# A wait on the evicted rows, moved from a group's first maximum to its split

### What is the reference?

```python
scores = jnp.einsum('bqhd,bkhd->bhqk', Q, K) / np.sqrt(HEAD_DIM)
attn = jax.nn.softmax(scores, axis=-1)
attn_out = jnp.einsum('bhqk,bkhd->bqhd', attn, V).reshape(B, N, D_MODEL)
x = x + gate1 * (attn_out @ Wo + bo)
```

### What was edited?

VectorE no longer waits for ROWS of group G - 2 ahead of the two maxima of the first beat of group G. In its place these wait for the split of group G - 2, which VectorE itself has made. The wait for ROWS of group G - 2 stands at the split of group G, behind that split's waits for its own last maxima.

```diff
                     for j in range(HALVES):
                         dve.wait_ge(*read_by_dve(("MAX", G // GROUPS, GROUP_BEATS * (G % GROUPS) + GROUP_BEATS - 1, j)))
+                    if G >= 2:
+                        dve.wait_ge(*read_by_act(("ROWS", G - 2, 0, 0)))
                     settle(dve.tensor_reduce(upper[:, :, 2:4], mx[:, G % 2, 0, :, :, 1].rearrange("p t j a -> p (t j) a").unsqueeze(3), AX_X, ALU.max, negate=True))
...
                     if G >= 2 and m % GROUP_BEATS == 0:
-                        dve.wait_ge(*read_by_act(("ROWS", G - 2, 0, 0)))
+                        dve.wait_ge(max_split, G - 1)
                     dve.wait_ge(max_full, FULL[n])
```

### Where does the old version spend its time?

One profiled execution on the slowest core, in us unless ns is written; L12 is line 12 of the kernel. 1 busy time (PEld: TensorE's weight loads), 2 busy tenths in 40 slices (PEclk: granted clock), 3 DMA queues, 4 the chain that ended last, 5 costly groups with the idle time before them and its releaser, 6 DMA issues.

```text
span 372.0 us, 10413 instructions
## 1 busy us (share of the span) xinstructions
PE 359.6 (97%) x3703; PEld 204.5 (55%) x3704; DVE 324.5 (87%) x769; ACT 315.4 (85%) x632; POOL 186.9 (50%) x290
## 2 busy tenths in 40 slices
PE   8989999999999999899999999999999999999996
PEld 3635445447555555555457455565545564557885
DVE  6399999999998999899999899998899999973672
ACT  5304888999998999879999789999899999998874
POOL 5395999944595045761224880216690102023774
PEclk9999999999999999999999999999999999999999
DMA  7720436310024000014000032000041000000001
GB/s 242 213 50 18 112 102 178 101 59 2 6 54 121 4 1 6 2 47 129 3 0 3 3 96 80 4 2 7 1 121 54 2 4 4 2 4 2 1 3 56
DMA packets 17187, 17.64 MB, mean 47 GB/s; under 512 B 2460, under 2 KB 15454, under 8 KB 17120
## 3 DMA queue, kind: packets, MB, share of 16 engines
q1 hardware_dynamic: 15840, 16.19, 15.5%
q10 hardware_dynamic: 1296, 0.79, 0.9%
HBM read 6.62 MB, written 0.52 MB: 19 GB/s over the span
## 4 chain that ended last, share of the span: by engine, by line
PE 76%; DVE 8%; ACT 5%; issue 4%; POOL 4%; ACTq 1%; DMA 1%; POOLq 0%; DVEq 0%
PE pv_ps L849 22%; PE max_ps L662 14%; PE exp_ps L671 11%; PE max_ps L795 7%; PE exp_ps L782 6%; DVE mx L1149 6%; PE exp_ps L631 4%; ACT probs L974 2%; PE exp_ps L717 2%; PE pv_ps L641 2%; PE max_ps L631 2%; PE max_ps L652 2%; PE exp_ps L834 2%; PE max_ps L753 1%; PE exp_ps L652 1%
## 5 line engine op out<-in xcount | busy, mean ns | idle before, releaser
L1149 DVE TENSOR_REDUCE mx<-max_ps 128x1 f32<-128x512 f32 x384 | 241.1, 682 | 9.5 <-PE max_ps L662 4.9
L974 ACT ACTIVATE probs<-exp_ps 128x512 f32<-128x512 f32 x384 | 200.3, 604 | 17.4 <-PE exp_ps L671 15.8
L662 PE MATMUL max_ps<-k_stack,q_stack 64*128 64x512 bf16 x384 | 111.4, 382 | 4.4 <-issue 1.7
L849 PE MATMUL pv_ps<-probs,v_ones 128*32 128x256 f32 x1536 | 103.2, 385 | 0.1
L671 PE MATMUL exp_ps<-q_stack,k_stack 64*128 64x256 bf16 x768 | 98.6, 272 | 0.2 <-DMA q_stack<-mrows 0.2
L1168 POOL TENSOR_SCALAR var_eps<-mv 128x2 f32<-128x2 f32 (+2 forms) x33 | 6.4, 193 | 138.1 <-DVE mv L1008 137.1
L849 PEld LDWEIGHTS pv_ps<-probs,v_ones 128*32 128x32 f32 x1536 | 43.0, 109 | 31.8 <-issue 9.4
L662 PEld LDWEIGHTS max_ps<-k_stack,q_stack 64*128 64x128 bf16 x384 | 31.9, 93 | 49.2 <-DVE mx L1149 30.1
L671 PEld LDWEIGHTS exp_ps<-q_stack,k_stack 64*128 64x128 bf16 x768 | 42.0, 94 | 28.7 <-ACT probs L974 13.3
L782 PE MATMUL exp_ps<-hT,w 128*128 128x256 f32 x96 | 26.7, 397 | 0.1
L1169 POOL TENSOR_TENSOR rstd<-var_eps,half 128x2 f32<-128x2 f32 (+2 forms) x33 | 23.5, 713 | 2.7
(11 more groups left out here) (129 smaller groups left out, 473.9 us busy)
## 6 DMA issues: line engine op xcount, KB each, us to landing
k_stack<-parts SPq DMA_DIRECT2D x36, 128.0 KB, 2.8
q_stack<-parts SPq DMA_DIRECT2D x30, 128.0 KB
w<-in_w_dram SPq DMA_DIRECT2D x4, 448.0 KB, 3.7
w<-in_w_dram SPq DMA_DIRECT2D x4, 256.0 KB, 2.8
w<-in_ada_dram SPq DMA_DIRECT2D x1, 896.0 KB, 5.0
w<-in_rows_dram SPq DMA_DIRECT2D x1, 832.0 KB, 7.1
q_stack<-mrows SPq DMA_DIRECT2D x48, 4.0 KB
x<-in_x_dram SPq DMA_DIRECT2D x2, 256.0 KB, 3.4
```

Source lines behind the costliest of these rows:

```text
L662: return pe.matmul(max_bank(n), half(q_stack, b, pair, j)[:, t * P:(t + 1) * P], half(k_stack, b, pair, j), start=True, stop=True)
L849: mm = pe.matmul(pv_ps[32 * j:32 * j + 32, cols_of(g // 2)], v_ones[:, b, kt, 4 * g + j, :], probs[:, (4 * i + j) % RING_P, cols_of(of_two ...
L974: act.activation(probs[:, tile % RING_P, :], exp_bank(e), ACT.Exp, scale=SCORE_SCALE[hc // 2 // NB]).then_inc(exp_read, 1)
L1149: dve.tensor_reduce(mx[:, G % 2, 0, t, j, 1, pair % 2:pair % 2 + 1], max_bank(n), AX_X, ALU.max).then_inc(max_read, 1)
```

### What were the times without the change?

| | before |
|---|---|
| median of 3 runs | 374.39 us (373.77 to 376.03) |
| profiled execution, its own time | 373.81 us |
| its span | 372.0 us |
| PE busy | 359.6 us (97%) |
| DVE busy | 324.5 us (87%) |
| ACT busy | 315.4 us (85%) |
| POOL busy | 186.9 us (50%) |
| chain that ended last | PE 76%, DVE 8%, ACT 5%, issue 4%, POOL 4% |

### What was predicted before the run?

VectorE was taken as a co-limit, with TensorE's next score product waiting for a bank. The bound 0.55 + 0.81 + 0.67 = 2.03 us, about three quarters taken: 374.39 - 1.5 = 372.9 us, 8 times in 10 between 371.3 and 374.7 us.

### Did it help?

Faster: a run takes 0.92% less time than it did.

| | before | after |
|---|---|---|
| median of 10 runs each | 374.67 us (373.77 to 376.03) | 371.26 us (370.23 to 373.80) |
| ratio, 95% interval | | 0.9908 [0.9887, 0.9928] |
| profiled execution, its own time | 373.81 us | 371.70 us |
| its span | 372.0 us | 369.9 us |

The two profiled executions differ by only 2.1 us, since that of before was one of its fastest and that of after was slower than its median (0.86 and 0.44 us off their medians).

A forecast was written before the change was run, and what follows sets the result against it.

The forecast's parts named there:

- The main cause: VectorE's first maxima in 4 groups waited 3.2 us in all; the change lets them start once their scores are there.
- The step that failed: Of VectorE's four waits, 3.2 us in all, at most 2.03 us reaches the end; 1.5 us was taken.
- three quarters: Share of the 2.03 us bound taken as gain, 1.5 us, as only half of the one wait followed came through.
- Group 29: Wait of 1.13 us at 209.38; counted 0.55 us, TensorE's own idle time ahead of the released product.
- Group 21: VectorE's wait of 0.81 us ahead of its maximum; counted at most whole, 0.81 us.
- Group 37: VectorE's wait of 0.67 us ahead of its maximum; counted at most whole, 0.67 us.
- Group 17: VectorE's wait of 0.62 us at 127.26 us; counted as nothing, since TensorE has dense work queued.
- The rival that was named: Extra wait exposed at 46 splits, 0.12 us each, 5.5 us: 378.4 us; held unlikely, slower by over 1% 0.06.
- the condition would be long met: At the split, at least eight maxima later, some 5 us, the moved wait was expected to be satisfied.

### Why the gain was twice the forecast

**The main cause, as forecast in kind.** VectorE, which frees TensorE's score banks in order, stood still 3.2 us in four groups (17, 21, 29 and 37) for evicted rows (`mrows`) of an earlier group that the common list of items places behind the maximum that waited for them. Beside 374.63 us for the kernel before, moving the wait in these four groups alone gave 371.64 us (ratio 0.9926 [0.9893, 0.9958]); moving it in the 42 others gave 374.65 us (1.0009 [0.9984, 1.0034]); a third buffer with the wait left in place gave 371.56 us (0.9918 [0.9893, 0.9942]). The rows protect only the split parts, which the split overwrites; the maxima overwrite what VectorE's own earlier split has read. So the wait stood some eight maxima earlier than the data needs.

**The step that failed: how much of the four waits reaches the end.** The forecast allowed 0, 0.81, 0.55 and 0.67 us in groups 17, 21, 29 and 37, called their sum of 2.03 us a bound, and took three quarters of it, 1.5 us. Between the same TensorE products the two traces differ by 0.23, 1.12, 1.03 and 0.79 us, 3.17 in sum, and the medians by 3.4 us (3.0 us with the wait moved in these four groups alone, 3.1 us with the third buffer). So nearly all of the wait arrives at the end. By group:

- Group 29 was put at 0.55 us, the idle time before one product, and the cut to three quarters was drawn from it. These are the weight loads of TensorE in before, from the timeline:

```profile
210.13 0.09 PEld L662 LDWEIGHTS max_ps<-k_stack,q_stack 64*128 64x128 bf16 x1 [0.83 <-DVE mx L1149]
...
210.72 0.09 PEld L662 LDWEIGHTS max_ps<-k_stack,q_stack 64*128 64x128 bf16 x1 [0.27 <-DVE mx L1149]
```

  The same two in after:

```profile
209.35 0.09 PEld L662 LDWEIGHTS max_ps<-k_stack,q_stack 64*128 64x128 bf16 x1
...
209.73 0.09 PEld L662 LDWEIGHTS max_ps<-k_stack,q_stack 64*128 64x128 bf16 x1
```

  One late VectorE stalled two products, 0.83 + 0.27 = 1.10 us by the loads, and 1.03 us came back. The idle time on the product's row hides part of the first stall, since the row of the products ahead of it is drawn beyond the time at which it could start. In after it starts at 209.45, while theirs runs to 209.62 (209.22 + 0.40):

```profile
209.22 0.40 PE L671 MATMUL exp_ps<-q_stack,k_stack 64*128 64x256 bf16 x4
209.45 0.38 PE L662 MATMUL max_ps<-k_stack,q_stack 64*128 64x512 bf16 x1
```

  The Trainium skill, "Perfetto Trace Analysis", section "Tensor Engine Instruction (MATMUL, LD_WEIGHTS)", says that the profiler estimates TensorE's end times rather than observing them; the 0.55 beside 0.83 us for one stall fits that.

- Group 21 was bounded by its own wait, 0.81 us, and gave 1.12. VectorE's queue holds a normalization (`xhat`) behind the maximum, and TensorE waited for that one too. Before, from the timeline:

```profile
154.36 1.07 PE L849 MATMUL pv_ps<-probs,v_ones 128*32 128x256 f32 x16
...
156.57 0.79 DVE L1072 TENSOR_SCALAR xhat<-x,mv,rstd 128x128 f32<-128x128 f32 x1
156.62 0.67 POOL L1197 TENSOR_TENSOR work<-work,parts 128x256 f32<-128x256 f32 x1
...
157.51 0.41 PE L717 MATMUL exp_ps<-ident,xhat 128*128 128x128 f32 x2 [0.41 <-DVE xhat L1072]
```

  After:

```profile
154.79 1.07 PE L849 MATMUL pv_ps<-probs,v_ones 128*32 128x256 f32 x16
...
155.87 0.73 POOL L1187 TENSOR_TENSOR xg<-x,gate_b 128x256 f32<-128x256 f32 x1
156.11 0.56 DVE L1072 TENSOR_SCALAR xhat<-x,mv,rstd 128x128 f32<-128x128 f32 x1
...
156.82 0.41 PE L717 MATMUL exp_ps<-ident,xhat 128*128 128x128 f32 x2
```

  Counted from the start of the products of line 849, `xhat` starts 0.89 us earlier (156.57 - 154.36 against 156.11 - 154.79) and is 0.23 us shorter: 1.12 us, which is what TensorE gained.

- Group 37 was put at its whole wait, 0.67 us, and gave 0.79. The operation of VectorE ahead of that maximum, before and after:

```profile
263.67 0.25 DVE L1008 BATCH_NORM_AGGREGATE mv<-bst 128x2 f32<-128x6 f32 x2
262.39 0.25 DVE L1008 BATCH_NORM_AGGREGATE mv<-bst 128x2 f32<-128x6 f32 x2
```

  In before the maximum started 0.92 us after this start (at 264.59), in after 0.17 us (at 262.56, ahead of the end of the other's record at 262.64). That is 0.75 us earlier, and three maxima in a row took 1.85 us there against 1.89: 0.79 us in all. So an idle time alone isn't a bound on what its removal gains.

- Group 17 was counted as nothing because TensorE had a long product chain queued, which did hide most of its 0.62 us. The two score products behind that chain stood 0.24 us apart (128.37 and 128.61 us), after the change they start together, and 0.23 us came back.

**The rival that was named, a cost of the added wait, did not show.** The forecast put up to 5.5 us on the added wait at 46 splits, had each been exposed at 0.12 us, and held that unlikely. The kernel with 42 of these added waits, and the four old ones left in place, took the time of before within its interval (0.34% at the far end, 1.3 us), and in the trace of the changed kernel no gap ahead of a split is over 0.09 us. That the condition would be long met, and that this carries no cost clear of the noise, held.

**Why the range missed.** It ended at 371.3 us because the sum was cut twice, by a too small idle time and by a factor drawn from it. The bare wait of 3.2 us, taken from the median of before (374.67 - 3.2 = 371.5 us), would have been the better forecast. The two profiled spans show less, 2.1 us. In the execution of the changed kernel TensorE was already 0.40 us behind at 117 us, earlier than the first of the four places (a weight load of line 652 starts at 117.88 us, in before at 117.48), and it lost 0.74 us to a late transfer of the rows at 170 us, a loss that none of the five other traces has.

### What carries over to other kernels?

Where several engines follow one common list, look for waits on an item that stands behind the waiter: here 4 of 46 waits were such, they were the only ones that cost anything, and placing the wait at the operation that really overwrites the data, or adding one buffer, removed them alike. When an engine that feeds TensorE stands still and TensorE waits on it, read the stall from the weight-load rows, add up all stalls until the late engine has caught up, and look at what else stands in that engine's queue: the gain can be the whole wait, and was more than it in two of the four places.

### What did the hardware show that was not expected?

**An operation of VectorE that took longer beside one of GpSimd.** `xhat` has a median of 0.346 us over its 30 instances. In before it took 0.79 us in group 21, in after 0.56, and in both it ended 0.07 us after the GpSimd operation that it overlapped (157.36 after 157.29, 156.67 after 156.60). So a delayed VectorE operation can also become a longer one; 0.79 came back in the kernel that kept the wait in this group, 0.56 to 0.57 in those that didn't. The Trainium skill, "SBUF — State Buffer", section "SBUF: two separate sides", tells of a port pair that GpSimd and some VectorE operations hold exclusively, so that the one that comes second blocks until the other's instruction is done. The two ends agree with it, the start in before doesn't: `xhat` began at 156.57, 0.05 us ahead of GpSimd's operation. Nor is overlap enough, as in before another `xhat` ran wholly beside a GpSimd operation and kept its usual length:

```profile
144.67 0.87 POOL L1242 TENSOR_SCALAR xhat<-x,mv,rstd 128x128 f32<-128x128 f32 x1
144.70 0.34 DVE L1072 TENSOR_SCALAR xhat<-x,mv,rstd 128x128 f32<-128x128 f32 x1
```

No run here isolated it, and the cause stays open.

**Half clock near the start, not in every execution.** The rows are a window's length, busy time of PE, PEld, DVE, ACT and POOL with counts, TensorE's granted clock, DMA share and GB/s. Before:

```profile
16.00:18.00 2.00, 2.00 (x20) 2.00 (x20) 0.00 (x0) 1.39 (x4) 0.65 (x1) 1.00 1.17 233
22.00:28.00 6.00, 5.69 (x42) 1.55 (x42) 5.75 (x13) 0.80 (x2) 5.30 (x8) 1.00 0.04 10
```

The kernel with the wait moved in four groups:

```profile
16.00:18.00 2.00, 2.00 (x20) 2.00 (x20) 0.00 (x0) 1.29 (x4) 1.03 (x2) 1.00 1.18 223
22.00:28.00 6.00, 6.00 (x26) 1.80 (x26) 3.56 (x6) 0.60 (x1) 4.07 (x6) 0.50 0.01 1
```

TensorE was busy at 2.4 GHz (granted 1.00) in both at 16 to 18 us; in the second it then ran at 1.2 GHz (granted 0.50) at 22 to 28 us and made 26 products where the other made 42. The weight load of line 652 that starts at 117.48 us in before starts at 121.66 here, 4.18 us later. This profiled execution took 375.29 us against its median of 371.64. Among the ten runs of the changed kernel the two with a mean granted clock of 1.000 took 370.23 and 370.44 us, and the two with 0.986 took 373.46 and 373.80: a scatter as large as the change. No trace of those runs shows where they lost it; in the trace above it was some 100 us ahead of the first of the four places. The clock doesn't make the gain: at a mean of 1.000 three runs of the kernel before took 373.38 to 373.81 us, and at 0.995 the medians are 374.60 (15 runs) and 371.27 us (6 runs of the changed kernel), 3.3 us apart. Comparing the same pair of products in two traces removes this scatter.
